# Pass two of a long cross attention: the second pair's whole exponentials in SBUF, one GpSimd add a chunk, four probability slots

## The chip, the cores and the metric

One core of one Trainium2 chip. The metric is the device time of one launch in microseconds, the median of several runs.

## The reference

512 queries of width 512 pass through three residual stages. The change lies in the first, a cross attention over 8704 keys (the 512 positions themselves and 8192 of a context), with 8 heads of 64:

```python
q1 = split_heads(x1 @ Wq1, N1)
k = jnp.concatenate([x1 @ Wk1, x2 @ Wk2])          # by heads; v likewise
sim = jnp.einsum('bihd,bjhd->bhij', q1, k) * scale
attn = jax.nn.softmax(sim, axis=-1)
out = jnp.einsum('bhij,bjhd->bihd', attn, v).reshape(B, N1, h * d) @ Wo + bo
...
x = x + _L0_xattn_ref(_layernorm(x), ctx_1024, ...)
x = x + _L0_attn_ref(_layernorm(x), ...)            # 8 heads of 128 over a latent of 64
x = x + _L0_ffn_ref(_layernorm(x), ...)             # two layers: local attention, gated FFN
```

All is float32. The kernel splits operands into a high part (fp32r) and the rest, and adds the products.

## The kernel before

Pass one projects keys and values in 17 chunks of 512 positions, writes them to HBM and keeps maxima of approximate scores. Pass two goes through the 8 heads, 17 chunks each. A chunk is two pairs of 128-key tiles; a pair is one 128x1024 step on ScalarE and VectorE. TensorE computes a pair's scores into one of three double banks; ScalarE takes the exponential twice, rounded to fp32r into a probability slot and whole back into the bank; VectorE subtracts (the low part), then adds the whole exponentials to the denominator, of the second pair only half, and GpSimd adds the other half from the high and the low part. TensorE multiplies both parts with the values one chunk later. A bank is free for scores when VectorE has added from it; a slot is free when the values' matmuls are done. Each head's total is turned into inverse denominators while the next head runs.

Of the kernel before, what the change touches and what calls it, by code (L numbers as in the profile page):

```python
# [12 lines left out]
P = 128  # L13
# [35 lines left out]
BODY = 3  # L49

# [34 lines left out]
def build(nc, x_t, ctx_t, wq1, w1, w2, wo_a, bo, wq_b, wdown, wkup, wvup, wo_b,  # L85
          wqkv, wo_c, vecs, wffn, rope, k_dram, v_dram, out_t):
    with ExitStack() as st:
# [28 lines left out]
        with ExitStack() as first:  # L116
# [3 lines left out]
            V = sb(first, "v_ring", [P, BODY, NT, 2 * DH], F32R)  # L120
            with ExitStack() as project:
# [16 lines left out]
            TB2 = sb(first, "lat_hi_one", [P, CHUNK], F32R)  # L138
            VB = sb(first, "lat_v_hi_one_lo", [P, NT, 3 * DH], F32R)
# [10 lines left out]

        x1n = Y[:, :, 1:N + 1]
# [49 lines left out]
        s_ready, e_hi, e_done, pl_done = sem("s_ready"), sem("e_hi"), sem("e_done"), sem("pl_done")  # L201
        s_free, pv_pair, den_last = sem("s_free"), sem("pv_pair"), sem("den_last")
        ol_ready, o_out, den_sum = sem("ol_ready"), sem("o_out"), sem("den_sum")
        den_half, ds_half = sem("den_half"), sem("ds_half")
# [46 lines left out]
        LOOPED = 4  # L251
# [5 lines left out]
        def pass_of(h, c):  # L257
            return CHUNKS * h + c

        def is_chunk(c, *numbers):  # L260
            return isinstance(c, int) and c in numbers

        def over_head(eng, step):

            for h in range(H):
                for c in range(first_chunks(h)):
                    step(h, c, pass_of(h, c), pass_of(h, c) % BODY)
                g0 = pass_of(h, first_chunks(h))
                with eng.Fori(0, LOOPED) as i:
                    for u in range(BODY):  # L270
                        step(h, i * BODY + first_chunks(h) + u, i * BODY + g0 + u, (g0 + u) % BODY)
                for c in range(first_chunks(h) + LOOPED * BODY, CHUNKS):
                    step(h, c, pass_of(h, c), pass_of(h, c) % BODY)

        def pair_slot(g, j, r):

            return (2 * r + j) % BODY
# [49 lines left out]
        def _(sp):  # L327
# [81 lines left out]
            def step(h, c, g, r):  # L409
                if isinstance(g, int) and g < BODY:  # L410
                    return
                sp.wait_ge(s_ready, 2 * g - 2 * BODY + 2)
                keys_load(h, c, r)
                sp.wait_ge(pv_pair, 2 * g - 2 * BODY + 2)
                values_load(h, c, r)
                for at, dst, src in LATER:
                    if h == at[0] and is_chunk(c, at[1]):
                        sp.dma_start(dst, src).then_inc(later_in, 16)
# [50 lines left out]
        def _(pe):  # L469
# [96 lines left out]
            def cross_scores(h, g, j, r, turn):  # L566

                pi = 2 * g + j
                if not (isinstance(pi, int) and pi < 3):
                    pe.wait_ge(s_free, pi - 2)  # L570
                if j == 0:
                    pe.wait_ge(t_in[r], 32 * turn + 32)
                k = pair_slot(g, j, r)
                for y in range(2):
                    t = 2 * j + y
                    mm(SP[k][:, y, :], T1[:, r, t * P:(t + 1) * P], QD[:, h, :], start=True, stop=False)  # L576
                    last = mm(SP[k][:, y, :], T2[0:DH + 1, r, t * P:(t + 1) * P], Q2[0:DH + 1, h, :], start=False, stop=True)  # L577
                last.then_inc(s_ready, 1)

            def cross_values(h, c, g, j, r, turn):  # L580

                pe.wait_ge(pl_done, 2 * g + j + 1)
                if j == 0:
                    pe.wait_ge(v_in[r], 16 * turn + 16)
                k = pair_slot(g, j, r)
                for y in range(2):
                    t = 2 * j + y
                    mm(OB2[:, h % 2, :], V[:, r, t, :], PHR[:, k, y, :], start=(c == 0 and t == 0), stop=False)  # L588
                    last = mm(OB2[:, h % 2, :], V[:, r, t, :], PLR[:, k, y, :], start=False, stop=(c == CHUNKS - 1 and t == NT - 1))  # L589
# [15 lines left out]
            def step(h, c, g, r):  # L605
                turn = g // BODY if isinstance(g, int) else None
                before = (h, c - 1) if c else (h - 1, CHUNKS - 1)
# [18 lines left out]
            for h in range(H):  # L626
                for c in range(first_chunks(h)):
                    step(h, c, pass_of(h, c), pass_of(h, c) % BODY)
                with pe.Fori(0, LOOPED) as i:
                    for u in range(BODY):  # L630
                        middle(h, pass_of(h, first_chunks(h)), u, i)
                for c in range(first_chunks(h) + LOOPED * BODY, CHUNKS):
                    step(h, c, pass_of(h, c), pass_of(h, c) % BODY)
                    if h and c == 14:
                        den_columns(h - 1)
                    if h and c == 16:
                        den_spread(h - 1)
            g = pass_of(H - 1, CHUNKS - 1)
            for j in range(2):
                cross_values(H - 1, CHUNKS - 1, g, j, g % BODY, g // BODY)  # L640
            pe.wait_ge(s_free, 2 * H * CHUNKS)
# [314 lines left out]
        def _(act):  # L956
# [68 lines left out]
            def cross_probs(g, j, r):  # L1025

                pi = 2 * g + j
                k = pair_slot(g, j, r)
# [8 lines left out]
            def step(h, c, g, r):  # L1037
                for j in range(2):
                    cross_probs(g, j, r)
                if h and is_chunk(c, 1):  # L1040
                    low_half(h - 1)
# [37 lines left out]
            def latent_denominator(h):  # L1079
# [4 lines left out]
                copy(DP[h % 2 * DH:h % 2 * DH + DH, h // 2 % 2, :], OB2[DH:P, h % 2, :]).then_inc(b_den, 1)  # L1084
# [127 lines left out]
        def _(dve):  # L1212
# [103 lines left out]
            def cross_lo(h, c, g, j, r):  # L1316

                pi = 2 * g + j
                k = pair_slot(g, j, r)
# [493 lines left out]
```

## Time and profile before

| | us |
|---|---|
| median of 3 runs (lowest, highest) | 1715.43 (1707.06, 1722.41) |
| profiled execution, its own time | 1730.58 |
| its span | 1728.8 |
| busy in the span: PE, DVE, ACT, POOL | 1676.2, 1290.1, 912.3, 618.5 |
| low parts of pass two (L1325), first and last start | 534.7, 1097.7 |

Busy time is time in which the profile shows an instruction under way; consecutive instructions of an engine overlap a little, and ends of matmuls are modelled, so a busy share near one doesn't alone say that an engine sets the time.

### The profile page before, as it was taken

How to read it: one execution, taken by the hardware profiler on the slowest of the kernel's cores; microseconds unless marked ns; L12 is line 12 of the kernel's file. 1: busy time of each engine (PE TensorE's matmuls, PEld its weight loads, DVE VectorE, ACT ScalarE, POOL GpSimd, SP SyncE). 2: the span in 40 equal slices, each digit the busy share in tenths (PEclk: the TensorE clock that was granted, in tenths of full speed). 3: DMA queues.
4: the chain of work that ended last, by engine and by line, in shares of the span. 5: the costliest groups of instructions: out<-in, count | busy, mean ns of one | idle time of the engine just before them, and what ended most of it. 6: DMA issues, size and time to landing. Idle time of an engine off the chain costs nothing.

```text
span 1728.8 us, 24289 instructions
## 1 busy us (share of the span) xinstructions
PE 1676.2 (97%) x6924; PEld 1172.5 (68%) x6924; DVE 1290.1 (75%) x1440; ACT 912.3 (53%) x1126; POOL 618.5 (36%) x495
## 2 busy tenths in 40 slices
PE   7999999999998999999999999998999999999997
PEld 4777777777746777767777677565548678568686
DVE  4888888888877999999999999537674731467312
ACT  5222222222216999999999999436453433346332
POOL 3111111111103666665766666300160224521242
PEclk8999999999998999999999999989996999978899
DMA  5777777777563555455554555100221122120021
GB/s 197 192 181 189 182 191 183 186 188 188 151 179 110 181 169 180 161 180 184 158 180 158 167 171 157 34 4 1 87 82 48 54 93 74 57 73 1 30 99 43
DMA packets 162651, 222.24 MB, mean 129 GB/s; under 512 B 14560, under 2 KB 84576, under 8 KB 161824
## 3 DMA queue, kind: packets, MB, share of 16 engines
q1 hardware_dynamic: 162592, 221.48, 43.8%
q8 instruction: 34, 0.56, 0.1%
q14 instruction: 25, 0.20, 0.0%
HBM read 144.74 MB, written 72.35 MB: 126 GB/s over the span
## 4 chain that ended last, share of the span: by engine, by line
PE 87%; DVE 8%; issue 3%; ACT 2%; DMA 0%; DVEq 0%; ACTq 0%
PE banks L519 23%; PE banks L588 8%; PE banks L947 7%; PE banks L576 7%; PE banks L589 6%; PE banks L577 6%; PE banks L540 5%; PE banks L928 3%; PE banks L662 3%; PE banks L789 2%; DVE p_lo_ring L1325 1%; PE banks L808 1%; PE banks L490 1%; PE banks L483 1%; PE banks L838 1%
## 5 line engine op out<-in xcount | busy, mean ns | idle before, releaser
L1293 DVE TENSOR_REDUCE cross_max<-banks 128x1024 f32 (+1 forms) x272 | 323.1, 1220 | 74.3 <-PE banks L540 74.2
L1325 DVE TENSOR_TENSOR p_lo_ring<-banks,p_hi_ring 128x1024 fp32r<-128x1024 f32 x272 | 330.4, 1215 | 6.0 <-ACT banks L1035 5.4
L1034 ACT ACTIVATE p_hi_ring<-banks 128x1024 fp32r<-128x1024 f32 x272 | 279.2, 1026 | 42.0 <-PE banks L577 38.0
L1035 ACT ACTIVATE banks<-banks 128x1024 f32<-128x1024 f32 x272 | 277.8, 1021 | 0.0
L588 PE MATMUL banks<-p_hi_ring,v_ring 128*128 128x512 f32 x544 | 230.4, 423 | 5.9 <-DVE p_lo_ring L1325 5.8
L576 PE MATMUL banks<-q_hi_twice,k_ring 128*128 128x512 f32 x544 | 229.3, 422 | 1.6 <-issue 1.6
L1645 POOL TENSOR_TENSOR den_last<-den_last,p_lo_ring 128x512 f32<-128x512 f32 x128 | 166.0, 1297 | 155.9 <-DVE p_lo_ring L1325 155.3
L577 PE MATMUL banks<-q_lo_shift,k_one_ring 65*128 65x512 f32 x544 | 217.9, 401 | 0.0
L589 PE MATMUL banks<-p_lo_ring,v_ring 128*128 128x512 f32 x544 | 214.7, 395 | 0.0
L1617 POOL TENSOR_TENSOR ctx_lo<-probs,ctx_hi 128x512 fp32r<-128x512 f32 x64 | 82.4, 1290 | 348.6 <-ACT ctx_hi L968 348.6
L1642 POOL TENSOR_TENSOR den_last<-den_last,p_hi_ring 128x512 f32<-128x512 f32 x128 | 165.5, 1293 | 22.8 <-ACT p_hi_ring L1034 6.8
L588 PEld LDWEIGHTS banks<-p_hi_ring,v_ring 128*128 128x128 f32 x544 | 102.5, 189 | 81.7 <-DVE p_lo_ring L1325 56.2
L1334 DVE TENSOR_TENSOR den_pairs<-den_pairs,banks 128x1024 f32<-128x1024 f32 x128 | 154.5, 1207 | 0.0
L968 ACT ACTIVATE probs_hi_lo<-banks 128x512 fp32r<-128x512 f32 x68 | 40.6, 597 | 197.9 <-PE banks L519 197.9
L576 PEld LDWEIGHTS banks<-q_hi_twice,k_ring 128*128 128x128 f32 x544 | 103.7, 191 | 52.3 <-DVE den_pairs L1334 28.7
L968 ACT ACTIVATE out_acc<-banks 128x512 fp32r<-128x512 f32 x68 | 40.7, 598 | 171.3 <-PE banks L519 171.3
L1722 POOL TENSOR_TENSOR c_v_hi_one_lo<-ffn_ring,c_k_hi_lo 128x1024 fp32r<-128x1024 f32 (+1 forms) x44 | 79.9, 1838 | 139.7 <-ACT c_k_hi_lo L968 139.7
L577 PEld LDWEIGHTS banks<-q_lo_shift,k_one_ring 65*128 65x128 f32 x544 | 104.3, 192 | 19.5 <-issue 1.4
L589 PEld LDWEIGHTS banks<-p_lo_ring,v_ring 128*128 128x128 f32 x544 | 103.3, 190 | 15.4
L1590 DVE SCALAR_TENSOR_TENSOR out_acc<-banks,layer_vectors,out_acc 128x512 f32<-128x512 f32 x22 | 16.5, 751 | 126.9 <-ACT out_acc L1201 126.9
L947 PE MATMUL banks<-probs_hi_lo,c_k_hi_lo 128*128 128x512 f32 x352 | 95.0, 400 | 2.1 <-ACT probs_hi_lo L1194 1.8
L1336 DVE TENSOR_TENSOR den_pairs<-den_pairs,banks 128x512 f32<-128x512 f32 x136 | 91.6, 673 | 0.0
(240 smaller groups left out, 2982.7 us busy)
## 6 DMA issues: line engine op xcount, KB each, us to landing
k_kept<-probs_hi_lo SPq DMA_DIRECT2D x272, 128.0 KB, 2.3
v_kept<-out_acc SPq DMA_DIRECT2D x68, 512.0 KB, 3.4
k_ring<-k_kept SPq DMA_DIRECT2D x136, 256.0 KB, 3.0
v_ring<-v_kept SPq DMA_DIRECT2D x136, 256.0 KB, 2.7
k_one_ring<-k_kept SPq DMA_DIRECT2D x136, 128.0 KB, 3.2
ffn_ring<-wffn SPq DMA_DIRECT2D x22, 768.0 KB, 4.4
probs<-ctx_t SPq DMA_DIRECT2D x64, 256.0 KB, 4.0
w_qkv_then_out<-wqkv SPq DMA_DIRECT2D x2, 3072.0 KB, 10.9
```

What stands on the lines that cost most here:

```text
L519: last = mm(OB2[:, x % 2, :], a, b, start=(y == 0), stop=(y == len(passes) - 1))
L576: mm(SP[k][:, y, :], T1[:, r, t * P:(t + 1) * P], QD[:, h, :], start=True, stop=False)
L577: last = mm(SP[k][:, y, :], T2[0:DH + 1, r, t * P:(t + 1) * P], Q2[0:DH + 1, h, :], start=False, stop=True)
L588: mm(OB2[:, h % 2, :], V[:, r, t, :], PHR[:, k, y, :], start=(c == 0 and t == 0), stop=False)
L589: last = mm(OB2[:, h % 2, :], V[:, r, t, :], PLR[:, k, y, :], start=False, stop=(c == CHUNKS - 1 and t == NT - 1))
L947: last = mm(banks[half][:], split_part(w, "up", j)[:, (2 * k + half) * P:(2 * k + half + 1) * P], a[:, k, :], start=(x == 0), stop=(x == l ...
L1034: nc.scalar.activation(PHR[:, k, :, :], SP[k][:], ACT.Exp, scale=SCALE_A).then_inc(e_hi, 1)
L1035: nc.scalar.activation(SP[k][:], SP[k][:], ACT.Exp, scale=SCALE_A).then_inc(e_done, 1)
L1293: nc.vector.tensor_reduce(CMX[:, 2 * p:2 * p + 2, qt, at].rearrange("p h c -> p (h c)"), SP[maxima_bank(j)][:], AX_X, ALU.max).then_inc(ap ...
L1325: tt(PLR[:, k, :, :], SP[k][:], PHR[:, k, :, :], ALU.subtract).then_inc(pl_done, 1)
L1642: gt(acc, acc, PHR[:, k, 1, :], ALU.add).then_inc(den_half, 1)
L1645: gt(acc, acc, PLR[:, k, 1, :], ALU.add).then_inc(den_last, 1)
```

## The change

The second pair's whole exponentials of a chunk go to SBUF (in two buffers laid over `probs`; those of a head's first chunk straight into that head's accumulator) instead of back into the bank. VectorE subtracts from there and no longer adds anything of the second pair. GpSimd adds them in one instruction of 1024 columns, after VectorE's subtraction. The bank of a second pair is free once ScalarE has read it twice. There are four slots of high and low parts where there were three, so the loops take six chunks, twice a head. GpSimd also builds each head's diagonal but the last, and forms the head's total with two adds, one of 1024 columns and one of 512.

```diff
+PROBS = 4
+UNROLL = 6
+LOOPED = 2
...
-            PHR = sb(first, "p_hi_ring", [P, 3, 2, N], F32R)
-            PLR = sb(first, "p_lo_ring", [P, 3, 2, N], F32R)
+            PLR = sb(first, "p_lo_ring", [P, PROBS, 2, N], F32R)
             DA = sb(first, "den_pairs", [P, 2, 2, N])
-            DP = sb(first, "den_last", [P, 2, N])
+            DP = sb(first, "den_last", [P, 2, 2, N])
...
+        PHR = PHL[:, 0:PROBS * 2 * N].rearrange("p (k y n) -> p k y n", k=PROBS, y=2)
+        EXP = PF[:].rearrange("p (k y) n -> p k y n", k=2)
...
+        class Step:
+
+            def __init__(self, h, c, i=None):
+                self.h, self.c, self.i = (h, c, i) if c >= 0 else (h - 1, CHUNKS + c, i)
+                self.r = (CHUNKS * self.h + self.c) % UNROLL
+
+            def at(self, first, each):
+                return first if self.i is None else self.i * each + first
+
+            def back(self, n):
+                return Step(self.h, self.c - n, self.i)
+
+            def number(self, n=0):
+                return self.at(CHUNKS * self.h + self.c + n, UNROLL)
+
+            def chunk(self):
+                return self.at(self.c, UNROLL)
+
+            def pair(self, j):
+                return self.at(2 * (CHUNKS * self.h + self.c) + j, 2 * UNROLL)
+
+            def among_first(self, n):
+                return self.i is None and CHUNKS * self.h + self.c < n
+
+            def is_chunk(self, *numbers):
+                return self.i is None and self.c in numbers
+
+            def added(self, n=0):
+                return self.at((CHUNKS - 1) * self.h + self.c + n, UNROLL)
+
+            def bank(self, j):
+                return (2 * self.r + j) % 3
+
+            def slot(self, j):
+                return (2 * self.r + j) % PROBS
+
+        def whole_probs(s):
+
+            return DP[:, s.h % 2] if s.is_chunk(0) else EXP[:, s.r % 2]
...
         def over_head(eng, step):
 
             for h in range(H):
-                for c in range(first_chunks(h)):
-                    step(h, c, pass_of(h, c), pass_of(h, c) % BODY)
-                g0 = pass_of(h, first_chunks(h))
+                first = first_chunks(h)
+                for c in range(first):
+                    step(Step(h, c))
...
-            def cross_scores(h, g, j, r, turn):
-
-                pi = 2 * g + j
-                if not (isinstance(pi, int) and pi < 3):
-                    pe.wait_ge(s_free, pi - 2)
+            def turn(s):
+                return s.at((CHUNKS * s.h + s.c) // BODY, UNROLL // BODY)
+
+            def cross_scores(s, j):
+
+                if not s.among_first(1) and not (s.among_first(2) and j == 0):
+                    if j:
+                        pe.wait_ge(s_free, s.number())
+                    else:
+                        pe.wait_ge(e_done, s.back(2).pair(2))
+                r = s.r % BODY
...
+                if s.h and s.is_chunk(14):
+                    den_columns(s.h - 1)
                 for j in range(2):
-                    cross_scores(h, g, j, r, turn)
-                    if c or h:
-                        if c == 1 and j == 0 and h >= 2:
-                            pe.wait_ge(o_paired, h - 1)
-                        hb, cb = before
-                        gb = g - 1
-                        cross_values(hb, cb, gb, j, (r - 1) % BODY, gb // BODY)
-
-            def middle(h, g0, u, i):
-                r = (g0 + u) % BODY
-                g = g0 + u + i * BODY
-                for j in range(2):
-                    cross_scores(h, g, j, r, (g0 + u) // BODY + i)
-                    cross_values(h, None, g - 1, j, (r - 1) % BODY, (g0 + u - 1) // BODY + i)
+                    cross_scores(s, j)
+                    if s.is_chunk(0) and s.h == 0:
+                        continue
+                    if s.is_chunk(1) and j == 0 and s.h >= 2:
+                        pe.wait_ge(o_paired, s.h - 1)
+                    cross_values(s.back(1), j)
+                if s.h and s.is_chunk(16):
+                    den_spread(s.h - 1)
...
-            def cross_probs(g, j, r):
-
-                pi = 2 * g + j
-                k = pair_slot(g, j, r)
-                act.wait_ge(s_ready, pi + 1)
-                if not (isinstance(pi, int) and pi < 3):
-                    act.wait_ge(pv_pair, pi - 2)
-                if j == 0 and not (isinstance(g, int) and g < 2):
-                    act.wait_ge(den_last, g - 1)
-                nc.scalar.activation(PHR[:, k, :, :], SP[k][:], ACT.Exp, scale=SCALE_A).then_inc(e_hi, 1)
-                nc.scalar.activation(SP[k][:], SP[k][:], ACT.Exp, scale=SCALE_A).then_inc(e_done, 1)
-
-            def step(h, c, g, r):
+            for p in range(PAIRS):
+                act.wait_ge(k_out[p], (CHUNKS + 1) * 64)
+
+            def cross_probs(s, j):
+
+                k = s.slot(j)
+                bank = SP[s.bank(j)]
+                act.wait_ge(s_ready, s.pair(j + 1))
+                if not s.among_first(2):
+                    act.wait_ge(pv_pair, s.pair(j - 3))
+                nc.scalar.activation(PHR[:, k, :, :], bank[:], ACT.Exp, scale=SCALE_A)
+                if j == 0:
+                    nc.scalar.activation(bank[:], bank[:], ACT.Exp, scale=SCALE_A).then_inc(e_done, 1)
+                    return
+                if s.is_chunk(0):
+                    if s.h >= 2:
+                        act.wait_ge(den_sum, s.h - 1)
+                elif not s.among_first(3):
+                    act.wait_ge(den_last, s.back(2).added())
+                nc.scalar.activation(whole_probs(s), bank[:], ACT.Exp, scale=SCALE_A).then_inc(e_done, 1)
...
+                if p in (0, 2):
+                    act.wait_ge(den_last, (CHUNKS - 1) * H - (p == 0))
...
-            def cross_lo(h, c, g, j, r):
-
-                pi = 2 * g + j
-                k = pair_slot(g, j, r)
-                dve.wait_ge(e_done, pi + 1)
-                if not (isinstance(pi, int) and pi < 3):
-                    dve.wait_ge(pv_pair, pi - 2)
-                if j == 0 and not (isinstance(g, int) and g < 2):
-                    dve.wait_ge(den_last, g - 1)
-                tt(PLR[:, k, :, :], SP[k][:], PHR[:, k, :, :], ALU.subtract).then_inc(pl_done, 1)
-                acc = DA[:, h % 2]
-                if j == 0 and is_chunk(c, 0):
-                    if h >= 2:
-                        dve.wait_ge(den_sum, h - 1)
-                    nc.vector.tensor_copy(acc, SP[k][:]).then_inc(s_free, 1)
+            def cross_lo(s, j):
+
+                k = s.slot(j)
+                bank = SP[s.bank(j)]
+                dve.wait_ge(e_done, s.pair(j + 1))
+                if not s.among_first(2):
+                    dve.wait_ge(pv_pair, s.pair(j - 3))
+                tt(PLR[:, k, :, :], whole_probs(s) if j else bank[:], PHR[:, k, :, :], ALU.subtract).then_inc(pl_done, 1)
+                if j:
                     return
-                dve.wait_ge(s_free, pi)
-                if j == 0:
-                    tt(acc, acc, SP[k][:], ALU.add).then_inc(s_free, 1)
-                else:
-                    tt(acc[:, 0, :], acc[:, 0, :], SP[k][:, 0, :], ALU.add).then_inc(s_free, 1)
-
-            def rows_of(h):
-                return slice(h % 2 * DH, (h % 2 + 1) * DH)
+                acc = DA[:, s.h % 2]
+                if s.is_chunk(0):
+                    if s.h >= 2:
+                        dve.wait_ge(den_sum, s.h - 1)
+                    nc.vector.tensor_copy(acc, bank[:]).then_inc(s_free, 1)
+                    return
+                dve.wait_ge(s_free, s.number())
+                tt(acc, acc, bank[:], ALU.add).then_inc(s_free, 1)
...
+                if h < H - 1:
+                    return
                 dve.wait_ge(fin_inv, h + 1)
-                if h:
-                    dve.wait_ge(fin_ready, h)
+                dve.wait_ge(fin_ready, h)
                 diagonal(RC, RL[:, h, :]).then_inc(fin_diag, 1)
...
-                k = pair_slot(g, 1, r)
-                acc = DP[:, h % 2, :]
-                pool.wait_ge(e_hi, 2 * g + 2)
-                if is_chunk(c, 0):
-                    if h >= 2:
-                        pool.wait_ge(den_sum, h - 1)
-                    pool.wait_ge(pl_done, 2 * g + 2)
-                    gt(acc, PHR[:, k, 1, :], PLR[:, k, 1, :], ALU.add).then_inc(den_last, 1)
+            def step(s):
+
+                if s.is_chunk(0):
+                    if s.h:
+                        den_total(s.h - 1)
                     return
-                if h and is_chunk(c, 1):
-                    den_total(h - 1)
-                pool.wait_ge(den_last, g)
-                gt(acc, acc, PHR[:, k, 1, :], ALU.add).then_inc(den_half, 1)
-                pool.wait_ge(den_half, half_count(h, g))
-                pool.wait_ge(pl_done, 2 * g + 2)
-                gt(acc, acc, PLR[:, k, 1, :], ALU.add).then_inc(den_last, 1)
-
-            def half_count(h, g):
-
-                return g - h
+                if s.h and s.is_chunk(15):
+                    spread_diagonal(s.h - 1)
+                acc = DP[:, s.h % 2]
+                pool.wait_ge(pl_done, s.pair(2))
+                if not s.among_first(2):
+                    pool.wait_ge(den_last, s.added(-1))
+                gt(acc, acc, whole_probs(s), ALU.add).then_inc(den_last, 1)
 
             def den_total(h):
 
-                pool.wait_ge(s_free, 2 * CHUNKS * (h + 1))
+                pool.wait_ge(s_free, CHUNKS * (h + 1))
+                pool.wait_ge(den_last, (CHUNKS - 1) * (h + 1))
+                pool.wait_ge(pl_done, PASSES // H * (h + 1))
+                gt(DA[:, h % 2, :, :], DA[:, h % 2, :, :], DP[:, h % 2, :, :], ALU.add).then_inc(ds_half, 1)
+                pool.wait_ge(ds_half, h + 1)
                 if h:
                     pool.wait_ge(fin_den, h)
-                gt(DS[:], DA[:, h % 2, 0, :], DA[:, h % 2, 1, :], ALU.add).then_inc(ds_half, 1)
-                pool.wait_ge(ds_half, h + 1)
-                pool.wait_ge(den_last, CHUNKS * (h + 1))
-                gt(DS[:], DS[:], DP[:, h % 2, :], ALU.add).then_inc(den_sum, 1)
+                gt(DS[:], DA[:, h % 2, 0, :], DA[:, h % 2, 1, :], ALU.add).then_inc(den_sum, 1)
+
+            def spread_diagonal(h):
+
+                pool.wait_ge(fin_inv, h + 1)
+                if h:
+                    pool.wait_ge(fin_ready, h)
+                gt(RC[:].rearrange("p (t q) -> p t q", t=QT), idF[:].unsqueeze(1).to_broadcast([P, QT, P]),
+                   RL[:, h, :].unsqueeze(2).to_broadcast([P, QT, P]), ALU.mult).then_inc(fin_diag, 1)
```

## Rows read from the trace of the kernel before

**Rows 1.** Windows: us, busy (x instructions) of each engine, clock, DMA share, GB/s.

```profile
840.00:910.00 70.00, 69.36 (x281) 49.37 (x280) 69.90 (x73) 65.05 (x69) 44.48 (x36) 1.00 0.54 173
```

**Rows 2.** Timeline, pass two: start, duration, engine.

```profile
957.13 0.39 PE L576 MATMUL banks<-q_hi_twice,k_ring 128*128 128x512 f32 x1
...
957.36 0.39 PE L577 MATMUL banks<-q_lo_shift,k_one_ring 65*128 65x512 f32 x1
```

**Rows 3.** VectorE by line and form: busy us, mean ns, idle before.

```profile
L1325 DVE TENSOR_TENSOR p_lo_ring<-banks,p_hi_ring 128x1024 fp32r<-128x1024 f32 x272 | 330.4, 1215 | 6.0 <-ACT banks L1035 5.4 <-issue 0.3
...
L1336 DVE TENSOR_TENSOR den_pairs<-den_pairs,banks 128x512 f32<-128x512 f32 x136 | 91.6, 673 | 0.0
...
L1235 DVE TENSOR_TENSOR recip<-ident,den_inverse 128x512 f32<-128x512 f32 x8 | 9.6, 1196 | 0.3
...
L1235 DVE TENSOR_TENSOR recip<-ident,norm_cols 128x512 f32<-128x512 f32 x5 | 3.5, 692 | 0.2
```

More of the change, by code:

```diff
@@ L120, in build @@
             V = sb(first, "v_ring", [P, BODY, NT, 2 * DH], F32R)
+            TB2 = sb(first, "lat_hi_one", [P, CHUNK], F32R)
+            VB = sb(first, "lat_v_hi_one_lo", [P, NT, 3 * DH], F32R)
             with ExitStack() as project:
@@ L200, in build @@
         t_in, v_in = [sem(f"t_in{r}") for r in range(BODY)], [sem(f"v_in{r}") for r in range(BODY)]
-        s_ready, e_hi, e_done, pl_done = sem("s_ready"), sem("e_hi"), sem("e_done"), sem("pl_done")
+        s_ready, e_done, pl_done = sem("s_ready"), sem("e_done"), sem("pl_done")
         s_free, pv_pair, den_last = sem("s_free"), sem("pv_pair"), sem("den_last")
         ol_ready, o_out, den_sum = sem("ol_ready"), sem("o_out"), sem("den_sum")
-        den_half, ds_half = sem("den_half"), sem("ds_half")
+        ds_half = sem("ds_half")
         ln_mean, ln_var, ln_root = sem("ln_mean"), sem("ln_var"), sem("ln_root")
@@ L253, in first_chunks, with rows_of @@
+        def whole_probs(s):
+            return DP[:, s.h % 2] if s.is_chunk(0) else EXP[:, s.r % 2]
+        def rows_of(h):
+            return slice(h % 2 * DH, (h % 2 + 1) * DH)
         def first_chunks(h):
             return 2 if h else BODY
[L257 to L261, printed above, removed]
         def over_head(eng, step):
             for h in range(H):
-                for c in range(first_chunks(h)):
-                    step(h, c, pass_of(h, c), pass_of(h, c) % BODY)
-                g0 = pass_of(h, first_chunks(h))
+                first = first_chunks(h)
+                for c in range(first):
+                    step(Step(h, c))
@@ L269, in over_head @@
                 with eng.Fori(0, LOOPED) as i:
[L270 to L277, printed above, removed]
+                    for u in range(UNROLL):
+                        step(Step(h, first + u, i))
@@ L279, in build @@
+                for c in range(first + LOOPED * UNROLL, CHUNKS):
+                    step(Step(h, c))
         B_ORDER = (["max"] * 8 + ["row"] + ["max"] * 2 + ["row"] + ["max"] * 4 + ["row"] + ["max"] * 2 +
@@ L407, in _ @@
                 sp.wait_ge(v_out[p], (CHUNKS + 1) * 16)
-            def step(h, c, g, r):
-                if isinstance(g, int) and g < BODY:
+            def step(s):
+                if s.among_first(BODY):
                     return
[L412 to L415, printed above, removed]
+                sp.wait_ge(s_ready, s.pair(2 - 2 * BODY))
+                keys_load(s.h, s.chunk(), s.r % BODY)
+                sp.wait_ge(pv_pair, s.pair(2 - 2 * BODY))
+                values_load(s.h, s.chunk(), s.r % BODY)
                 for at, dst, src in LATER:
-                    if h == at[0] and is_chunk(c, at[1]):
+                    if s.is_chunk(at[1]) and s.h == at[0]:
                         sp.dma_start(dst, src).then_inc(later_in, 16)
@@ L571, in cross_scores @@
                 if j == 0:
-                    pe.wait_ge(t_in[r], 32 * turn + 32)
-                k = pair_slot(g, j, r)
+                    pe.wait_ge(t_in[r], turn(s) * 32 + 32)
                 for y in range(2):
                     t = 2 * j + y
-                    mm(SP[k][:, y, :], T1[:, r, t * P:(t + 1) * P], QD[:, h, :], start=True, stop=False)
-                    last = mm(SP[k][:, y, :], T2[0:DH + 1, r, t * P:(t + 1) * P], Q2[0:DH + 1, h, :], start=False, stop=True)
+                    bank = SP[s.bank(j)][:, y, :]
@@ L578, in cross_scores, with cross_values @@
+                    mm(bank, T1[:, r, t * P:(t + 1) * P], QD[:, s.h, :], start=True, stop=False)
+                    last = mm(bank, T2[0:DH + 1, r, t * P:(t + 1) * P], Q2[0:DH + 1, s.h, :], start=False, stop=True)
                 last.then_inc(s_ready, 1)
-            def cross_values(h, c, g, j, r, turn):
-                pe.wait_ge(pl_done, 2 * g + j + 1)
+            def cross_values(s, j):
+                pe.wait_ge(pl_done, s.pair(j + 1))
+                r = s.r % BODY
                 if j == 0:
-                    pe.wait_ge(v_in[r], 16 * turn + 16)
-                k = pair_slot(g, j, r)
+                    pe.wait_ge(v_in[r], turn(s) * 16 + 16)
+                k = s.slot(j)
@@ L586, in cross_values @@
                 for y in range(2):
                     t = 2 * j + y
-                    mm(OB2[:, h % 2, :], V[:, r, t, :], PHR[:, k, y, :], start=(c == 0 and t == 0), stop=False)
-                    last = mm(OB2[:, h % 2, :], V[:, r, t, :], PLR[:, k, y, :], start=False, stop=(c == CHUNKS - 1 and t == NT - 1))
+                    mm(OB2[:, s.h % 2, :], V[:, r, t, :], PHR[:, k, y, :], start=(s.is_chunk(0) and t == 0), stop=False)
+                    last = mm(OB2[:, s.h % 2, :], V[:, r, t, :], PLR[:, k, y, :], start=False,
+                              stop=(s.is_chunk(CHUNKS - 1) and t == NT - 1))
@@ L603, in den_spread, with step @@
                 mm(OB2[:, h % 2, :], ones[:], RC[:], start=True, stop=True).then_inc(fin_ready, 1)
-            def step(h, c, g, r):
-                turn = g // BODY if isinstance(g, int) else None
-                before = (h, c - 1) if c else (h - 1, CHUNKS - 1)
+            def step(s):
+                if s.h and s.is_chunk(14):
+                    den_columns(s.h - 1)
                 for j in range(2):
-                    cross_scores(h, g, j, r, turn)
-                    if c or h:
-                        if c == 1 and j == 0 and h >= 2:
-                            pe.wait_ge(o_paired, h - 1)
-                        hb, cb = before
-                        gb = g - 1
-                        cross_values(hb, cb, gb, j, (r - 1) % BODY, gb // BODY)
@@ L624, in _ @@
+                    cross_values(s.back(1), j)
+                if s.h and s.is_chunk(16):
+                    den_spread(s.h - 1)
             pe.wait_ge(mrow_act, 2)
             pe.wait_ge(mrow_dve, 2)
[L626 to L637, printed above, removed]
@@ L638, in _ @@
-            g = pass_of(H - 1, CHUNKS - 1)
+            over_head(pe, step)
             for j in range(2):
-                cross_values(H - 1, CHUNKS - 1, g, j, g % BODY, g // BODY)
-            pe.wait_ge(s_free, 2 * H * CHUNKS)
+                cross_values(Step(H - 1, CHUNKS - 1), j)
+            pe.wait_ge(s_free, CHUNKS * H)
+            pe.wait_ge(e_done, PASSES)
             pe.wait_ge(later_in, 16 * 13)
@@ L1023, in _, with step @@
                 nc.scalar.activation(Q2[DH:DH + 1, 2 * y:2 * y + 2, :], SP[y][0:1, :, :], ACT.Copy, scale=-1.0).then_inc(mrow_act, 1)
-            def cross_probs(g, j, r):
-                pi = 2 * g + j
-                k = pair_slot(g, j, r)
-                act.wait_ge(s_ready, pi + 1)
-                if not (isinstance(pi, int) and pi < 3):
-                    act.wait_ge(pv_pair, pi - 2)
-                if j == 0 and not (isinstance(g, int) and g < 2):
-                    act.wait_ge(den_last, g - 1)
-                nc.scalar.activation(PHR[:, k, :, :], SP[k][:], ACT.Exp, scale=SCALE_A).then_inc(e_hi, 1)
-                nc.scalar.activation(SP[k][:], SP[k][:], ACT.Exp, scale=SCALE_A).then_inc(e_done, 1)
-            def step(h, c, g, r):
+            for p in range(PAIRS):
[16 more added lines that the diff above has]
+                nc.scalar.activation(whole_probs(s), bank[:], ACT.Exp, scale=SCALE_A).then_inc(e_done, 1)
+            def step(s):
                 for j in range(2):
-                    cross_probs(g, j, r)
-                if h and is_chunk(c, 1):
-                    low_half(h - 1)
+                    cross_probs(s, j)
+                if s.h and s.is_chunk(1):
+                    low_half(s.h - 1)
             def low_half(h):
@@ L1083, in latent_denominator @@
                     act.wait_ge(b_inv, 2 * (h // 2 - 1))
-                copy(DP[h % 2 * DH:h % 2 * DH + DH, h // 2 % 2, :], OB2[DH:P, h % 2, :]).then_inc(b_den, 1)
+                copy(DP[h % 2 * DH:h % 2 * DH + DH, h // 2 % 2, 0, :], OB2[DH:P, h % 2, :]).then_inc(b_den, 1)
             for i in range(2 * H):
@@ L1314, in _ @@
                 nc.vector.tensor_scalar(Q2[DH:DH + 1, 2 * y:2 * y + 2, :], bk[0:1, :, :], -1.0, None, ALU.mult).then_inc(mrow_dve, 1)
[L1316 to L1339 removed]
+            def cross_lo(s, j):
+                k = s.slot(j)
+                bank = SP[s.bank(j)]
[4 more added lines that the diff above has]
+                if j:
+                    return
+                acc = DA[:, s.h % 2]
[6 more added lines that the diff above has]
+                tt(acc, acc, bank[:], ALU.add).then_inc(s_free, 1)
             def take_out(h):
@@ L1358, in normalise_cross, with step @@
                 tt(OU[rows_of(h), h // 2, :], OU[rows_of(h), h // 2, :], OB2[rows_of(h), h % 2, :], ALU.mult).then_inc(o_paired, 1)
-            def step(h, c, g, r):
+            def step(s):
+                if s.h and s.is_chunk(14):
+                    invert_cross(s.h - 1)
                 for j in range(2):
-                    cross_lo(h, c, g, j, r)
-                if h:
-                    if is_chunk(c, 1):
-                        take_out(h - 1)
-                    if is_chunk(c, 14):
-                        invert_cross(h - 1)
-                    if is_chunk(c, 16):
-                        normalise_cross(h - 1)
+                    cross_lo(s, j)
+                if s.h and s.is_chunk(1):
+                    take_out(s.h - 1)
+                if s.h and s.is_chunk(16):
+                    normalise_cross(s.h - 1)
             over_head(dve, step)
@@ L1412, in latent_inverse @@
                     dve.wait_ge(b_out, 2 * (p - 2) + half + 1)
-                nc.vector.reciprocal(DA[:, p % 2, 0, cols], DP[:, p % 2, cols]).then_inc(b_inv, 1)
+                nc.vector.reciprocal(DA[:, p % 2, 0, cols], DP[:, p % 2, 0, cols]).then_inc(b_inv, 1)
             latent_queries_lo(0)
@@ L1647, in half_count, with step @@
-            def half_count(h, g):
-                return g - h
-            def den_total(h):
-                pool.wait_ge(s_free, 2 * CHUNKS * (h + 1))
+            def step(s):
+                if s.is_chunk(0):
+                    if s.h:
+                        den_total(s.h - 1)
+                    return
+                if s.h and s.is_chunk(15):
[5 more added lines that the diff above has]
+                gt(acc, acc, whole_probs(s), ALU.add).then_inc(den_last, 1)
```

5 lines of the change are left out of this document (removed).

## The prediction

> Where the change acts, in pass two of the cross attention, VectorE is the limit: 69.90 of 70 us busy over one head of 17 chunks, while ScalarE is busy 65.05 us [rows 1]. A chunk takes 4.12 us there. TensorE's matmuls follow one another every 0.23 us [rows 2], so its 16 a chunk need 3.74 us, 63.5 us a head, about 65 us with the denominator's matmuls. TensorE and ScalarE thus have a floor some 5 us a head below the present time.
>
> The change takes from VectorE the half add of each chunk (0.67 us, 17 a head) [rows 3] and the diagonal of each head but the last (1.20 us) [rows 3]: some 11 to 12 us a head, so VectorE falls to about 58 us and is no longer the limit. GpSimd does one add of 1024 columns in place of two of 512, so about the same 2.6 us a chunk (44.48 us a head now) [rows 1], and some 4 us a head more for totals and diagonal; at 49 us it stays clear of the end. The four slots and the loop of six chunks move no work. I take about 3.5 of the 5 us a head, because scores, two exponentials, subtraction and add must hand the banks round with little slack, and because the second subtraction now reads both operands from SBUF: a VectorE instruction that does so took 692 ns elsewhere and 1196 ns in this pass, beside GpSimd [rows 3]. GpSimd's add, 2.6 us from the subtraction's end, just fits into the 2.6 us before the next one, so they should touch only at a head's totals. Eight heads give 28 us; the last total is 2.6 us later, as two of its adds are twice as long. Sum: 1715.4 - 28 + 2 = 1689 us.
>
> The strongest way to end slower: the second subtraction does meet GpSimd in every chunk and doubles from 1.2 to 2.3 us, VectorE then needs some 78 us a head, and the time is about 1780 us; the order of the two makes this unlikely, as GpSimd starts only when the subtraction is over.
>
> I predict 1689 us, 8 times in 10 between 1674 and 1708 us; faster by over 1% 0.72, within 1% 0.20, slower by over 1% 0.08.

## The result, and the profile after

The changed kernel took 1709.17 us (median of 20 runs, 1697.53 to 1720.10) against 1716.57 us for the kernel before in the same comparison. The ratio is 0.9945, with a 95% interval of 0.9921 to 0.9969: faster by some 9 us, where 26 were forecast. The profiled execution's span is 1710.5 us.

Windows of the kernel after, the stretch of [rows 1]:

```profile
840.00:910.00 70.00, 68.42 (x287) 51.36 (x285) 63.59 (x55) 66.01 (x71) 44.12 (x19) 1.00 0.54 177
```

VectorE is busy 63.59 of 70 us where it was 69.90, and TensorE does 287 matmuls in the stretch instead of 281. VectorE's busy time fell by 6.3 us in the stretch, about half of the 11 to 12 us a head that were forecast, and the pass gained only 2%. The groups by line, from the page after; they answer to [rows 3]:

```profile
L1671 POOL TENSOR_TENSOR den_last<-den_last,probs 128x1024 f32<-128x1024 f32 x128 | 308.5, 2410 | 282.9 <-DVE p_lo_ring L1360 282.9
...
L1360 DVE TENSOR_TENSOR p_lo_ring<-banks,probs_hi_lo 128x1024 fp32r<-128x1024 f32 x136 | 166.4, 1223 | 58.5 <-ACT banks L1063 58.5
...
L1360 DVE TENSOR_TENSOR p_lo_ring<-probs,probs_hi_lo 128x1024 fp32r<-128x1024 f32 x128 | 164.1, 1282 | 1.1 <-ACT probs L1070 1.0
L1370 DVE TENSOR_TENSOR den_pairs<-den_pairs,banks 128x1024 f32<-128x1024 f32 x128 | 154.9, 1210 | 0.0
```

VectorE now has idle time (58.5 us ahead of the first subtraction of a chunk). The second subtraction (from `probs`) has a mean above that of the first. The tile's view of the kernel after (duration in ns, min/median/max, first and last start in us) shows the spread:

```profile
L1360 DVE TENSOR_TENSOR p_lo_ring<-banks,probs_hi_lo x136: 1204/1225/1227, 537.3 to 1084.8; 128x1024 fp32r<-128x1024 f32 x136
L1360 DVE TENSOR_TENSOR p_lo_ring<-probs,probs_hi_lo x128: 1208/1220/2067, 544.3 to 1087.0; 128x1024 fp32r<-128x1024 f32 x128
...
L1360 DVE TENSOR_TENSOR p_lo_ring<-den_last,probs_hi_lo x8: 1216/2315/2350, 539.5 to 1022.9; 128x1024 fp32r<-128x1024 f32 x8
```

The last row occurs once a head, in its first chunk, so a head takes (1022.9 - 539.5) / 7 = 69.1 us. Before, GpSimd's first add of a head started at 538.3 us in the first head and at 1033.1 us in the last: 70.7 us a head. From one add of VectorE (L1370; before, L1334) to the next I read the length of each chunk, as a mean of the fifth and the sixth head:

| us | chunks 3 to 13, mean | chunk 14 | 15 | 16 | next head's 0 | 1 | 2 | head |
|---|---|---|---|---|---|---|---|---|
| before | 4.00 | 3.99 | 5.39 | 4.00 | 4.70 | 3.99 | 4.70 | 70.8 |
| after | 3.86 | 4.70 | 3.74 | 4.24 | 5.15 | 4.51 | 4.44 | 69.2 |

The eleven ordinary chunks gain 1.6 us a head; the six around a head's end, 26.8 us in both kernels, gain nothing.

What happens there, on the timeline of VectorE and GpSimd after (start, duration, engine):

```profile
882.32 1.22 DVE L1360 TENSOR_TENSOR p_lo_ring<-banks,probs_hi_lo 128x1024 fp32r<-128x1024 f32 x1 [0.80 <-ACT banks L1063]
883.42 2.40 POOL L1678 TENSOR_TENSOR den_pairs<-den_pairs,den_last 128x1024 f32<-128x1024 f32 x1
883.46 1.21 DVE L1367 COPY den_pairs<-banks 128x1024 f32<-128x1024 f32 x1
884.59 2.31 DVE L1360 TENSOR_TENSOR p_lo_ring<-den_last,probs_hi_lo 128x1024 fp32r<-128x1024 f32 x1
...
885.89 2.15 POOL L1682 TENSOR_TENSOR den_sum<-den_pairs 128x512 f32<-128x512 f32 x1
...
886.95 0.50 PE L630 MATMUL banks<-probs_hi_lo,v_ring 128*128 128x512 f32 x1 [1.01 <-DVE p_lo_ring L1360]
```

The subtraction starts at 884.59 us. GpSimd's total (L1678) ends at 885.82 us, and the subtraction 1.08 us after that. GpSimd's next add takes 2.15 us instead of 1.29. TensorE waits 1.01 us for the subtraction. Two chunks earlier, in chunk 15, the same happens beside GpSimd's diagonal (L1689), which ends at 876.16 us:

```profile
875.11 1.05 POOL L1689 TENSOR_TENSOR recip<-ident,den_inverse 128x512 f32<-128x512 f32 x1
875.18 2.06 DVE L1360 TENSOR_TENSOR p_lo_ring<-probs,probs_hi_lo 128x1024 fp32r<-128x1024 f32 x1
```

And in the ordinary chunks, one loop over two chunks, rows of three engines from the timeline after:

```profile
902.46 0.51 PE L630 MATMUL banks<-probs_hi_lo,v_ring 128*128 128x512 f32 x1
...
903.50 0.39 PE L617 MATMUL banks<-q_hi_twice,k_ring 128*128 128x512 f32 x1
...
904.62 1.03 ACT L1061 ACTIVATE probs_hi_lo<-banks 128x1024 fp32r<-128x1024 f32 x1
...
905.55 1.02 ACT L1063 ACTIVATE banks<-banks 128x1024 f32<-128x1024 f32 x1
...
906.60 1.23 DVE L1360 TENSOR_TENSOR p_lo_ring<-banks,probs_hi_lo 128x1024 fp32r<-128x1024 f32 x1 [0.44 <-ACT banks L1063]
...
907.74 1.21 DVE L1370 TENSOR_TENSOR den_pairs<-den_pairs,banks 128x1024 f32<-128x1024 f32 x1
...
908.87 1.22 DVE L1360 TENSOR_TENSOR p_lo_ring<-probs,probs_hi_lo 128x1024 fp32r<-128x1024 f32 x1
...
910.14 0.50 PE L630 MATMUL banks<-probs_hi_lo,v_ring 128*128 128x512 f32 x1
```

Each starts when the one above it is done: values of the second pair, scores of the next first pair, two exponentials, subtraction, add, subtraction, values again. That is 7.68 us for two chunks (902.46 to 910.14 us), 3.84 a chunk, though no engine has that much work.

At the start of the pass one more thing differs. ScalarE's timeline, before and then after:

```profile
528.43 1.28 ACT L1034 ACT_TABLE_LOAD   x1
```

```profile
534.00 1.28 ACT L1061 ACT_TABLE_LOAD   x1 [4.29 <-PE banks L618]
```

The load now follows TensorE's first scores (L618), and the first exponential starts 13.5 us after the start of the last projection's rounding instead of 12.6 us (521.79 to 535.29 us; before, 520.12 to 532.74 us).

Windows of the stages behind pass two, from the output projection to the end, before and then after:

```profile
1112.00:1728.80 616.80, 586.39 (x2397) 413.87 (x2396) 299.90 (x410) 247.90 (x339) 163.89 (x141) 0.91 0.16 52
```

```profile
1101.00:1710.50 609.50, 579.29 (x2399) 409.02 (x2397) 299.94 (x410) 248.19 (x339) 164.18 (x141) 0.93 0.16 53
```

VectorE, ScalarE and GpSimd have the same work there in both kernels. The two profiled executions differ by some 7 us in these stages, with a granted clock of 0.91 and 0.93, so the spans of the two profiles (1728.8 and 1710.5 us) are not to be compared as a whole.

### The profile page after: what moved, and what is told of

Read it like the earlier page. It is cut to its first block, busy times and chain, and to the rows that moved or that the text cites. A ratio compares the mean times of both kernels' runs of the same rounds, so it can differ in the third digit from the quotient of the medians.

```text
span 1710.5 us, 23576 instructions
## 1 busy us (share of the span) xinstructions
PE 1651.3 (97%) x6924; PEld 1177.4 (69%) x6924; DVE 1224.6 (72%) x1297; ACT 909.0 (53%) x1126; POOL 608.1 (36%) x366
## 4 chain that ended last, share of the span: by engine, by line
PE 87%; DVE 6%; ACT 3%; issue 3%; DVEq 0%; POOL 0%; ACTq 0%; POOLq 0%
PE banks L554 23%; PE banks L630 7%; PE banks L973 7%; PE banks L631 7%; PE banks L617 6%; PE banks L618 6%; PE banks L575 5%; PE banks L954 3%; PE banks L688 3%; PE banks L815 2%; DVE p_lo_ring L1360 2%; PE banks L834 2%; PE banks L525 1%; PE banks L518 1%; ACT banks L1063 1%
## 5 line engine op out<-in xcount | busy, mean ns | idle before, releaser
L1671 POOL TENSOR_TENSOR den_last<-den_last,probs 128x1024 f32<-128x1024 f32 x128 | 308.5, 2410 | 282.9 <-DVE p_lo_ring L1360 282.9
L1061 ACT ACTIVATE probs_hi_lo<-banks 128x1024 fp32r<-128x1024 f32 x272 | 279.9, 1029 | 29.6 <-PE banks L618 24.9
L630 PE MATMUL banks<-probs_hi_lo,v_ring 128*128 128x512 f32 x544 | 225.8, 415 | 12.8 <-DVE p_lo_ring L1360 12.8
L617 PE MATMUL banks<-q_hi_twice,k_ring 128*128 128x512 f32 x544 | 222.2, 409 | 1.6 <-issue 1.6
L618 PE MATMUL banks<-q_lo_shift,k_one_ring 65*128 65x512 f32 x544 | 218.2, 401 | 0.0
L1360 DVE TENSOR_TENSOR p_lo_ring<-banks,probs_hi_lo 128x1024 fp32r<-128x1024 f32 x136 | 166.4, 1223 | 58.5 <-ACT banks L1063 58.5
L1360 DVE TENSOR_TENSOR p_lo_ring<-probs,probs_hi_lo 128x1024 fp32r<-128x1024 f32 x128 | 164.1, 1282 | 1.1 <-ACT probs L1070 1.0
L1370 DVE TENSOR_TENSOR den_pairs<-den_pairs,banks 128x1024 f32<-128x1024 f32 x128 | 154.9, 1210 | 0.0
L630 PEld LDWEIGHTS banks<-probs_hi_lo,v_ring 128*128 128x128 f32 x544 | 102.9, 189 | 70.2 <-DVE p_lo_ring L1360 49.9
L1063 ACT ACTIVATE banks<-banks 128x1024 f32<-128x1024 f32 x136 | 138.8, 1021 | 0.0
L1070 ACT ACTIVATE probs<-banks 128x1024 f32<-128x1024 f32 x128 | 130.3, 1018 | 0.0
L618 PEld LDWEIGHTS banks<-q_lo_shift,k_one_ring 65*128 65x128 f32 x544 | 104.3, 192 | 22.1 <-issue 1.4
```

Source lines behind the costliest of these rows:

```text
L617: mm(bank, T1[:, r, t * P:(t + 1) * P], QD[:, s.h, :], start=True, stop=False)
L618: last = mm(bank, T2[0:DH + 1, r, t * P:(t + 1) * P], Q2[0:DH + 1, s.h, :], start=False, stop=True)
L630: mm(OB2[:, s.h % 2, :], V[:, r, t, :], PHR[:, k, y, :], start=(s.is_chunk(0) and t == 0), stop=False)
L1061: nc.scalar.activation(PHR[:, k, :, :], bank[:], ACT.Exp, scale=SCALE_A)
L1063: nc.scalar.activation(bank[:], bank[:], ACT.Exp, scale=SCALE_A).then_inc(e_done, 1)
L1360: tt(PLR[:, k, :, :], whole_probs(s) if j else bank[:], PHR[:, k, :, :], ALU.subtract).then_inc(pl_done, 1)
```

## Experiments

All are edits of the changed kernel. The first four share their runs of the kernel before (median 1718.18 us); for the fifth it took 1714.42 us and for the sixth 1718.86 us. Lengths of a head and of its chunks are means of the fifth and the sixth head, as in the table, if nothing else is said.

**GpSimd's totals and diagonal made narrow.**

```diff
+                few = slice(0, N if h in (0, H - 1) else 8)
-                gt(DA[:, h % 2, :, :], DA[:, h % 2, :, :], DP[:, h % 2, :, :], ALU.add).then_inc(ds_half, 1)
+                gt(DA[:, h % 2, :, few], DA[:, h % 2, :, few], DP[:, h % 2, :, few], ALU.add).then_inc(ds_half, 1)
...
-                gt(DS[:], DA[:, h % 2, 0, :], DA[:, h % 2, 1, :], ALU.add).then_inc(den_sum, 1)
+                gt(DS[:, few], DA[:, h % 2, 0, few], DA[:, h % 2, 1, few], ALU.add).then_inc(den_sum, 1)
...
-                gt(RC[:].rearrange("p (t q) -> p t q", t=QT), idF[:].unsqueeze(1).to_broadcast([P, QT, P]),
-                   RL[:, h, :].unsqueeze(2).to_broadcast([P, QT, P]), ALU.mult).then_inc(fin_diag, 1)
+                m = P if h == 0 else 2
+                gt(RC[:].rearrange("p (t q) -> p t q", t=QT)[:, :, 0:m], idF[:, 0:m].unsqueeze(1).to_broadcast([P, QT, m]),
+                   RL[:, h, :].unsqueeze(2).to_broadcast([P, QT, m]), ALU.mult).then_inc(fin_diag, 1)
```

> Leaves out most columns of GpSimd's totals (8 of 512) and of its diagonal (8 of 512) for the heads 1 to 6; head 0's stay whole, as a control in the same run. Theory: these instructions meet VectorE's subtraction from SBUF twice a head (2.04 and 2.31 us instead of 1.22) and the delay passes down the chain. Then these two subtractions fall to 1.2 us, a head takes 67 us or less instead of 69.2, and the kernel some 12 to 16 us less than the changed one, about 1695 us. Rival: the slow chunks around a head's end come from TensorE's own extra matmuls and from the waits between engines. Then the subtractions may get shorter, but a head stays within 0.5 us of 69.2 and the kernel within 4 us of 1709.

Measured: 1702.40 us, ratio to before 0.9909 (0.9873 to 0.9946). The tile's view of this run:

```profile
L1360 DVE TENSOR_TENSOR p_lo_ring<-den_last,probs_hi_lo x8: 1214/1216/1216, 540.1 to 1016.0; 128x1024 fp32r<-128x1024 f32 x8
```

That subtraction takes 1.22 us in every head now. Where the totals are narrow a head takes 67.7 us: chunk 16 falls from 4.24 to 3.96 us, the next head's chunk 0 from 5.15 to 4.60 and its chunk 1 from 4.51 to 3.74, while chunk 2 rises by 0.13. Head 0's diagonal was built whole, while head 1 ran, and there chunk 16 and the next chunk 0 keep 4.24 and 5.15 us; chunk 1 behind them, with narrow totals, takes 3.74. So the diagonal and the totals each cost about 0.8 us, chunk 2 gives 0.1 back, and 1.5 us a head is what the meetings of the two engines cost. The ordinary chunks don't move. Six heads were freed, and each gave less than the 2 us expected; the kernel's ratio fell from 0.9945 to 0.9909, about 6 us, with intervals that overlap, so it is the heads' lengths that decide.

**VectorE's add made narrow.**

```diff
-                    nc.vector.tensor_copy(acc, bank[:]).then_inc(s_free, 1)
+                    nc.vector.tensor_scalar(acc, bank[:], 1.0, None, ALU.add).then_inc(s_free, 1)
...
-                tt(acc, acc, bank[:], ALU.add).then_inc(s_free, 1)
+                tt(acc[:, :, 0:16], acc[:, :, 0:16], bank[:, :, 0:16], ALU.add).then_inc(s_free, 1)
```

> VectorE's add of a chunk covers 32 of 1024 columns (its instruction and its signal stay; a head's first chunk adds one to each column in place of the copy). Theory: an ordinary chunk takes 3.84 us on average, not TensorE's 3.74, because of a loop over two chunks: values of the second pair, scores of the next first pair, two exponentials, subtraction, add, subtraction, 7.68 us in all, with the add standing between the subtractions. With the add gone from it the loop has 1 us of slack, and the chunk falls to 3.74 or 3.75 us; about 9 us less for the kernel from the 11 ordinary chunks of 8 heads, and more if the chunks at the heads' ends gain too: 1690 to 1700 us. Rival: ScalarE's four exponentials and their handing over set the 3.84 us. Then the ordinary chunk stays at 3.84 us and the kernel above 1704 us.

Measured: 1698.71 us, ratio 0.9871 (0.9793 to 0.9948). The ordinary chunk takes 3.73 us, which is 16 matmuls of 0.233 us, and a head 67.3 us. ScalarE still runs its four exponentials in each chunk, so it isn't what held the chunk at 3.84 us. VectorE's timeline in this run:

```profile
903.54 1.22 DVE L1360 TENSOR_TENSOR p_lo_ring<-banks,probs_hi_lo 128x1024 fp32r<-128x1024 f32 x1 [0.64 <-ACT banks L1063]
904.68 0.18 DVE L1370 TENSOR_TENSOR den_pairs<-den_pairs,banks 128x32 f32<-128x32 f32 x1
905.40 1.23 DVE L1360 TENSOR_TENSOR p_lo_ring<-probs,probs_hi_lo 128x1024 fp32r<-128x1024 f32 x1 [0.54 <-ACT probs L1070]
```

The second subtraction now waits for ScalarE's exponentials and no longer for VectorE's own add. Of the 1.9 us a head, 1.4 come from the eleven ordinary chunks; the rest comes from the chunks at a head's end. The edit leaves most of the sum out; whether the whole add, moved behind the second subtraction, would do as well was not tried.

**Both edits together.**

> The two edits before this one together. Theory: the meeting at the head's end and the loop through VectorE's add are the two parts by which a head exceeds TensorE's own work, 63.5 us and about 1.5 us of denominators; so 65 to 66 us a head and 1675 to 1688 us, the sum of both gains or a little less. Rival: another wait takes their place, and the two together bring no more than the larger of the two alone.

Measured: 1682.35 us, ratio 0.9792 (0.9717 to 0.9867). The tile's view and the windows:

```profile
L1360 DVE TENSOR_TENSOR p_lo_ring<-den_last,probs_hi_lo x8: 1215/1216/3157, 540.6 to 1003.8; 128x1024 fp32r<-128x1024 f32 x8
```

```profile
840.00:910.00 70.00, 69.73 (x301) 55.38 (x300) 48.60 (x58) 68.33 (x74) 41.50 (x20) 1.00 0.60 184
```

A head takes 66.0 us; TensorE does 301 matmuls in the stretch, 14 more than in the changed kernel. The two parts nearly add up: 1.5 and 1.9 us a head alone, 3.2 together.

**GpSimd's add started with the subtraction.**

```diff
-                pool.wait_ge(pl_done, s.pair(2))
+                pool.wait_ge(pl_done, s.pair(0))
+                pool.wait_ge(e_done, s.pair(2))
```

> GpSimd's add of a chunk no longer waits for VectorE's subtraction of the same exponentials but starts with it, when ScalarE has written them. Theory: VectorE reading both operands from SBUF and GpSimd's add hold each other up wherever they overlap, so in every chunk the subtraction takes 2.0 to 2.3 us instead of 1.22, VectorE needs about 4.4 us a chunk, a head takes 74 to 78 us and the kernel 1750 to 1780 us. Rival: they overlap without harm, the long subtractions at the head's end having another cause; then the subtraction stays at 1.2 us and the kernel within 5 us of 1709.

Measured: 1826.22 us, one run. The tile's view, then GpSimd and VectorE on the timeline:

```profile
L1360 DVE TENSOR_TENSOR p_lo_ring<-probs,probs_hi_lo x128: 1219/2664/3336, 544.0 to 1196.3; 128x1024 fp32r<-128x1024 f32 x128
```

```profile
899.63 2.40 POOL L1672 TENSOR_TENSOR den_last<-den_last,probs 128x1024 f32<-128x1024 f32 x1 [2.41 <-ACT probs L1070]
904.49 2.40 POOL L1672 TENSOR_TENSOR den_last<-den_last,probs 128x1024 f32<-128x1024 f32 x1 [2.46 <-ACT probs L1070]
...
900.49 2.62 DVE L1360 TENSOR_TENSOR p_lo_ring<-probs,probs_hi_lo 128x1024 fp32r<-128x1024 f32 x1
903.04 1.21 DVE L1360 TENSOR_TENSOR p_lo_ring<-banks,probs_hi_lo 128x1024 fp32r<-128x1024 f32 x1
904.17 1.20 DVE L1370 TENSOR_TENSOR den_pairs<-den_pairs,banks 128x1024 f32<-128x1024 f32 x1
905.30 2.68 DVE L1360 TENSOR_TENSOR p_lo_ring<-probs,probs_hi_lo 128x1024 fp32r<-128x1024 f32 x1
```

The harm is in nearly every chunk, and larger than expected: a head takes 82.8 us (mean of seven). The subtraction doesn't run at half speed: GpSimd's add keeps its 2.40 us and ends at 902.03 and 906.89 us; the subtraction ends 1.08 and 1.09 us after that, about its own working time. So it does in all 117 chunks of this run in which it started during GpSimd's add, whatever was left of the add. It waits for GpSimd's whole instruction. The first subtraction and the add, with one operand in the banks, keep their 1.2 us beside GpSimd.

**A VectorE instruction in the place of the removed half add.**

```diff
                 if j:
+                    if not s.is_chunk(0):
+                        dve.wait_ge(s_free, s.number(1))
+                        nc.vector.tensor_scalar(SQ[:, 0, :], X[:, 0, :], 1.0, None, ALU.mult)
                     return
```

> The changed kernel with one more VectorE instruction of 512 columns behind the second subtraction of each chunk but a head's first, in the place of the half add that the change removed (a product with one, from SBUF to a tile that nobody reads, so it frees no bank and no one waits for it; such an instruction took 538 ns in the trace). It leaves the four slots, the early freeing of the second pair's bank and GpSimd's one add as they are. Theory: what the change gained is VectorE's time alone, which was 4.00 us a chunk with no idle time. Then the ordinary chunk goes back to between 3.9 and 4.0 us, the head to 70 to 71.5 us, and the kernel to 1715 to 1725 us. Rival: the gain came from the slots or from the bank that ScalarE frees early; then the chunk stays at 3.84 us, and the kernel within 4 us of 1709.

Measured: 1714.57 us, ratio 0.9969 (0.9926 to 1.0012). This decides nothing: the instruction took 420 ns, less than expected, and fitted into VectorE's idle time ahead of the first subtraction, so the ordinary chunk stayed at 3.84 us under either theory, and only the chunks at a head's end grew.

**A fill of the right length in its place.**

```diff
-                        nc.vector.tensor_scalar(SQ[:, 0, :], X[:, 0, :], 1.0, None, ALU.mult)
+                        nc.vector.memset(SQ[:, :, 0:340], 0.0)
```

> The run before this one couldn't decide: its added instruction took 420 ns and just filled VectorE's idle time. Here the changed kernel gets behind the second subtraction of each chunk but a head's first a VectorE fill of 680 columns of a tile that nobody reads; by the fills in the trace (1338 ns for 1536, 3472 ns for 4096) it takes about 0.6 us, what the removed half add took from start to start, and it reads nothing from SBUF. Theory: the change gained VectorE's time and nothing else, so the ordinary chunk goes back to 4.0 us, VectorE has no idle time there, a head takes 70.5 us or more, and the kernel 1716 us or more. Rival: the slots or the early freeing of the bank made the gain; then the chunk stays near 3.84 us and the kernel within 4 us of 1709.

Measured: 1734.38 us, ratio 1.0084 (1.0040 to 1.0128). VectorE's timeline has no idle time:

```profile
912.99 1.21 DVE L1360 TENSOR_TENSOR p_lo_ring<-probs,probs_hi_lo 128x1024 fp32r<-128x1024 f32 x1
914.29 0.62 DVE L1364 MEMSET square_ring<- 128x680 f32 x1
914.84 1.15 DVE L1360 TENSOR_TENSOR p_lo_ring<-banks,probs_hi_lo 128x1024 fp32r<-128x1024 f32 x1
915.92 1.20 DVE L1373 TENSOR_TENSOR den_pairs<-den_pairs,banks 128x1024 f32<-128x1024 f32 x1
917.04 1.21 DVE L1360 TENSOR_TENSOR p_lo_ring<-probs,probs_hi_lo 128x1024 fp32r<-128x1024 f32 x1
```

From 912.99 to 917.04 us a chunk takes 4.05 us, and a head 71.9 us (mean of seven; 70.7 in the kernel before). With VectorE's time put back, the slots and the early free bank bring nothing. Whether the gain would be there without them was not tried.

## Why the prediction was wrong

The forecast was 1689 us, from 28 us gained in pass two of the cross attention and 2 lost behind it. The kernel gained about 9 us. The direction and the mechanism of the gain were right; the size of the gain per head was not: 1.6 us and not 3.5, because two losses, VectorE's add inside the longest loop of dependences and VectorE's meetings with GpSimd, cost 3.2 us a head and not 1.5.

- **What limited the kernel before: right.** VectorE was busy 69.90 of 70 us in the pass, with a chunk every 4.00 us. The change took some 0.6 us a chunk from it: the add of half of the second pair's exponentials. With a fill of 0.62 us put behind each chunk's second subtraction in the changed kernel, a chunk took 4.05 us and the kernel 1734.38 us (0.84% above the kernel before). With VectorE's time put back nothing of the gain was left.
- **How much VectorE was relieved: too much.** The forecast took 11 to 12 us a head from VectorE's busy time. It fell by 8 us, from 70.7 to 62.7 us (fifth and sixth head). Of the rest, 1.9 us are two subtractions a head that waited for GpSimd (2.06 and 2.31 us instead of 1.22). Some 1.5 us, an estimate, come from idle time: an instruction that follows another at once is shown to start 0.1 us before the end of the one ahead, and that overlap now goes missing once a chunk. VectorE was still no longer the limit. GpSimd needed 44.1 us a head and not 49, as its add of 1024 columns took 2.41 us and not 2.6.
- **The new floor: a microsecond too low.** The forecast put TensorE's work at about 65 us a head. With VectorE's add cut to 32 columns, and GpSimd's totals and diagonal to 8, a head took 66.0 us and the kernel 1682.35 us (ratio to before 0.9792), with TensorE busy 69.73 of 70 us. A head before took 70.8 us and not 70, so the room was 4.8 us, close to the 5 of the forecast.
- **"I take about 3.5 of the 5 us a head": this term was mis-sized, and it is the main cause of the miss.** 1.5 us a head were set aside for the handing round of the banks and for the meeting of VectorE and GpSimd together. They cost 3.2 us: with both taken out, by these two cuts together, a head fell from 69.2 to 66.0 us. So a head went from 70.8 only to 69.2 us, 1.6 us, 13 us over eight heads instead of 28.
- **The banks' hand-over costs 1.9 us a head.** TensorE's values of a chunk's second pair and scores of the next first pair, ScalarE's two exponentials, and VectorE's subtraction, add and subtraction follow one another, and together they take 7.68 us for two chunks. TensorE's 32 matmuls of 0.233 us would take 7.46. The add of 1.13 us stands in this chain only because VectorE runs it between the two subtractions. With that add cut to 32 columns and all else kept, the ordinary chunk fell from 3.86 to 3.73 us, a head to 67.3 us and the kernel to 1698.71 us. The profile before has the durations for this sum: two exponentials 2.05 us, subtraction, add and subtraction 3.64, eight matmuls 1.86, together 7.55 us, above TensorE's 7.46 even without the hand-overs. Counting each engine's load alone doesn't show it.
- **The two engines' meetings cost 1.5 us a head.** That they would touch "only at a head's totals" was nearly right (the head's diagonal is the other place), but the price of it was not worked out. GpSimd's add of 2.41 us starts at the second subtraction's end and, with that subtraction's 1.22 us, fills 3.63 of a chunk's 3.84 us, so anything more that GpSimd does meets a subtraction. Twice a head it does: with the diagonal in chunk 15 and with the totals behind the last chunk. The subtractions took 2.06 and 2.31 us instead of 1.22, and TensorE waited 1.01 us for the second. With totals and diagonal cut to 8 columns for six heads, those heads took 67.7 us and the kernel 1702.40 us.
- **How they touch was read wrongly.** The forecast read the diagonal's 1196 ns beside GpSimd, against 692 ns elsewhere, as doubled work, so a subtraction that met GpSimd throughout would take 2.3 us and the kernel 1780 us. With GpSimd's add started when the exponentials are ready, the subtraction took 2.66 us in the median, a head 82.8 us (mean of seven) and the kernel 1826.22 us: the subtraction ends 1.08 us after GpSimd's instruction does, whatever the overlap. It waits for the whole of it. The Trainium skill says so in "SBUF — State Buffer", section "Who interferes with whom": a VectorE instruction with two SBUF inputs contends with a GpSimd instruction that reads SBUF, and the contention is an exclusive lock. The trace agrees, in both directions: GpSimd's 512-column add took 2.15 us when the subtraction was ahead of it and 1.29 otherwise. That the slow case did not come about was right, because GpSimd waits for the subtraction's end.
- **Outside the heads: small.** From the last second subtraction to the output projection's matmuls 12.3 us passed, and 12.0 before, so the later total cost some 0.3 us and not 2. The start of the pass lost 0.9 us: ScalarE's table load of 1.28 us, which had run 4 us ahead of the first exponential, came only when TensorE's first scores were done, behind the new waits for the stored keys. The forecast didn't have it; that the waits are its cause wasn't tried. Thirteen less these two is 11.8 us, within the interval of the measured gain (5.3 to 13.6 us).
- **The clock: no term of the forecast.** TensorE's granted clock, a mean over the execution, differs from one execution to the next, and the time follows it: the kernel before took 1706.46 us at 0.979 and 1731.26 us at 0.961, the changed kernel 1697.53 us at 0.977 and 1720.10 us at 0.960. The median clock of the changed kernel's 20 runs was 0.9675; 34 runs of the kernel before, made beside the experiments, had 0.9715. A straight line of one slope through both sets, an estimate, gives 1.3 us for 0.001 of the clock and 13.0 us between the kernels at the same clock, which is what the eight heads gained; by this estimate the lower clock took some 5 us of it. On the same line the kernel with narrow totals and diagonal is 9.1 us below the changed one (six heads of 1.5 us make 9), the one with the narrow add 13.5 (eight of 1.9 make 15), and the one with both 23.8. In the profiles the clock is 1.00 in the middle of the pass and lower in the stages behind it (0.91 and 0.93), which the change leaves alone. Why the changed kernel's runs were granted less is open.

## What to carry to other kernels

When the busiest engine is relieved, sum the longest loop of dependences as well as each engine's load: here 7.68 us for two chunks stood above TensorE's 7.46, and the instruction to look at was one that an engine's queue puts in the loop and the data don't. When operands move from the banks to SBUF to hand an add to GpSimd, the VectorE instruction that now has two SBUF inputs must be kept apart from all of GpSimd's instructions that read SBUF, not only from the one that was moved: a rare one (here the total and the diagonal) cost about 0.8 us each time, with a subtraction held up by 0.8 and 1.1 us. A plan in which GpSimd's work just fits between two such instructions leaves no room for these. Before two medians are compared, compare their clocks: here a difference of 0.004 was worth some 5 us, against a gain of 13.

## What the runs showed of the hardware

- A VectorE subtraction of 1024 columns with both inputs in SBUF takes 1.22 us alone, like one that reads a bank. Against a GpSimd add that started first it ends 1.08 us after that add (902.03 to 903.11 us, 906.89 to 907.98 us, 885.82 to 886.90 us), and 1.08 or 1.09 us after it in all 117 chunks where they met in the run with GpSimd's add started early, so its length depends on when the other started.
- One with an operand in the banks kept its 1.2 us beside GpSimd's add.
- GpSimd's add of 1024 columns took 2.41 us, less than two of 512 (1.29 each).
- A VectorE product with a constant, SBUF to SBUF, 512 columns, took 420 ns in the run that had it as filler in pass two, where a similar one elsewhere took 538 ns; why was not looked into.
